# DLRM interaction tower: the border of TensorE's loop moved behind the second pair of lookups

## What was changed

`later_block` is cut in two: `first_pairs(s)` has the lookups of the first four tables, the transposes of the packed features of the tile before, and the first group of transposed rows; `rest_of_block(s)` has all that follows. The first piece of block 1 stands ahead of the loop, a turn of the loop is the rest of block s and the first pieces of block s + 1, and the rest of block 7 stands behind the loop. The loop has six turns instead of seven. The order of TensorE's products, their operands and their waits stay the same, and nothing changes on the other engines.

```diff
--- before.py
+++ after.py
@@ -423,14 +423,22 @@
                 pe.wait_ge(w2_in, 16)
                 layer2(0)
 
-            def later_block(s):
-                for j in range(NM):
+            def first_pairs(s):
+
+                for j in range(4):
                     if j % 2 == 0:
                         wait_lookup(s, j // 2, False)
                     look_up(j, range(VC))
                     if j == 1:
                         turn_feats(T * s - 1, 1)
-                    if j in (3, 5, 7, 9):
+                later_turn(s, 0, 0)
+
+            def rest_of_block(s):
+                for j in range(4, NM):
+                    if j % 2 == 0:
+                        wait_lookup(s, j // 2, False)
+                    look_up(j, range(VC))
+                    if j in (5, 7, 9):
                         later_turn(s, 0, (j - 3) // 2)
                 layer1(T * s - 1, 1)
                 gram(T * s, 0, T * FILLS * s + T + FILLS, PAIRS * s + PAIRS - 1)
@@ -451,8 +459,12 @@
 
             pe.wait_ge(ident_ok, 1)
             first_block()
-            with pe.Fori(1, S) as s:
-                later_block(s)
+
+            first_pairs(1)
+            with pe.Fori(1, S - 1) as s:
+                rest_of_block(s)
+                first_pairs(s + 1)
+            rest_of_block(S - 1)
             end()
 
         @block.scalar
```

## What the kernel has to compute

```python
e = jnp.stack([tbl_0[ids[:, 0]], tbl_1[ids[:, 1]],
...
], axis=1)
sd = jnp.einsum('bfd,bd->bf', sparse_values, dense_features)
ss = jnp.einsum('bfd,bgd->bfg', sparse_values, sparse_values)
iu, ju = jnp.triu_indices(F, k=1)
pairs = ss[:, iu, ju]
z = jnp.concatenate([dense_features, sd, pairs], axis=1)
...
h = jnp.concatenate([z, r_dense_features], axis=1)
h = jnp.maximum(h @ W_top1 + b_top1, 0.0)
h = jnp.maximum(h @ W_top2 + b_top2, 0.0)
y = h @ W_top3
```

## Baseline

| | |
|---|---|
| time, median of 3 runs | 409.64 us (407.13 to 412.58) |
| profiled execution, its own time | 408.96 us |
| its span | 406.8 us |
| TensorE matmul busy | 340.7 us (84%), 6292 instructions |
| TensorE weight load busy | 322.0 us (79%) |
| VectorE busy | 262.1 us (64%) |
| GpSimd busy | 252.2 us (62%) |
| ScalarE busy | 104.2 us (26%) |
| mean granted TensorE clock | 0.954 of full speed |
| chain that ended last | TensorE 76%, issue 10%, VectorE 7% |

### One profiled run, no edit

How to read it: one execution, slowest core, us unless ns; L and a number is a source line. 1 busy time by engine, 2 the same in 40 slices (tenths; PEclk the granted TensorE clock), 3 DMA queues, 4 the chain that set the end, 5 groups by cost and what they waited for, 6 DMA issues and landing times.

```text
span 406.8 us, 14123 instructions
## 1 busy us (share of the span) xinstructions
PE 340.7 (84%) x6292; PEld 322.0 (79%) x6292; DVE 262.1 (64%) x501; ACT 104.2 (26%) x212; POOL 252.2 (62%) x267
## 2 busy tenths in 40 slices
PE   0668486998899994998989996799889998599786
PEld 0668385997799883998989985799779987599675
DVE  4999494794569672496739955199548956090212
ACT  3243330232313240122303231123302332032121
POOL 5787777777777777777675777347675777500000
PEclk9998979999999998899899999699999999699899
DMA  7866643344314424234132333114332333100000
GB/s 224 269 205 203 192 130 93 66 105 101 87 52 105 112 56 89 53 104 112 49 90 61 104 84 87 36 53 104 82 86 66 101 87 88 48 2 0 10 5 1
DMA packets 20157, 36.63 MB, mean 90 GB/s; under 512 B 6125, under 2 KB 9069, under 8 KB 20108
## 3 DMA queue, kind: packets, MB, share of 16 engines
q1 hardware_dynamic: 11788, 18.85, 16.8%
q0 software_dynamic: 8320, 17.06, 16.3%
HBM read 35.88 MB, written 0.01 MB: 88 GB/s over the span
## 4 chain that ended last, share of the span: by engine, by line
PE 76%; issue 10%; DVE 7%; ACT 3%; DMA 3%; SPq 0%; DVEq 0%
PE lk L329 18%; PE lk L331 17%; PE gm L364 13%; PE mx L388 11%; PE mx L398 7%; PE tp L342 7%; DVE onehot L562 4%; PE mx L384 3%; DVE table_lo L548 2%; DMA weights<-in_tbl_dram 2%; ACT eT L481 2%; DMA idb<-in_id_columns_dram 1%; PE mx L375 1%; ACT featsT L488 1%; DVE gram_i L567 1%
## 5 line engine op out<-in xcount | busy, mean ns | idle before, releaser
L307 POOL DMA_INDIRECT rows<-in_tbl_dram,ids_sb x260 | 251.5, 967 | 99.5 <-issue 74.7
L562 DVE TENSOR_SCALAR onehot<-idb,row_of 128x513 fp32r<-128x513 int32 x312 | 205.9, 740 | 47.8 <-PE lk L331 43.2
L329 PE MATMUL lk<-onehot,table_hi 128*128 128x256 f32 x624 | 161.5, 297 | 37.3 <-issue 19.2
L331 PE MATMUL lk<-onehot,table_lo 128*128 128x256 f32 x624 | 157.1, 290 | 0.0
L329 PEld LDWEIGHTS lk<-onehot,table_hi 128*128 128x128 f32 x624 | 124.2, 199 | 31.0 <-issue 30.9
L331 PEld LDWEIGHTS lk<-onehot,table_lo 128*128 128x128 f32 x624 | 123.9, 198 | 8.6 <-issue 8.5
L364 PE MATMUL gm<-eT 128*27 128x27 f32 x4096 | 52.4, 194 | 23.0 <-issue 15.7
L470 ACT ACTIVATE eT<-lk 128x512 f32<-128x512 f32 x39 | 26.2, 671 | 177.6 <-PE lk L331 177.6
L364 PEld LDWEIGHTS gm<-eT 128*27 128x27 f32 x4096 | 43.9, 104 | 31.9 <-issue 29.2
L567 DVE STREAM_TRANSPOSE gram_i<-gm 128x864 f32<-128x864 f32 x16 | 17.3, 1083 | 79.5 <-PE gm L364 79.5
L388 PE MATMUL mx<-featsT,weights 117*128 117x128 f32 x384 | 55.3, 281 | 1.0 <-ACT featsT L488 0.3
(11 more groups left out here) (24 smaller groups left out, 76.8 us busy)
## 6 DMA issues: line engine op xcount, KB each, us to landing
idb<-in_id_columns_dram SPq DMA_DIRECT2D x39, 258.0 KB
weights<-in_tbl_dram SPq DMA_DIRECT2D x10, 512.0 KB, 5.6
rows<-in_tbl_dram,ids_sb POOLq DMA_INDIRECT x260, 6.0
dT<-in_r_dense_features_dram SPq DMA_DIRECT2D x16, 64.0 KB
weights<-in_W_top_dram SPq DMA_DIRECT2D x1, 702.0 KB
weights<-in_W_top_dram SPq DMA_DIRECT2D x1, 512.0 KB, 3.9
h1T<-in_W_top_dram SPq DMA_DIRECT2D x1, 256.0 KB, 8.7
weights<-in_W_top_dram SPq DMA_DIRECT2D x1, 256.0 KB, 2.5
```

What stands on the lines that cost most here:

```text
L307: pool.indirect_dma_start(rows[t % T][:, x - NM0, :], None, tables[f], bass.IndirectOffsetOnAxis(ids_sb[:, t, f:f + 1], 0)).then_inc(rows_ ...
L329: pe.matmul(lk[q % 2][:, h, :], table_hi[:, j, c, :], onehot[q % 3][:, c, BS * h:BS * h + BS], start=(c == 0), stop=False)
L331: last_mm = pe.matmul(lk[q % 2][:, h, :], table_lo[:, j, c, :], onehot[q % 3][:, c, BS * h:BS * h + BS], start=False, stop=(c == VC - 1))
L562: dve.tensor_scalar(onehot[q % 3][:, c, 0:IDP * IDW], idb[n % 2][:, :, 0:IDW], row_of[:, c:c + 1], None, ALU.is_equal).then_inc(onehot_ok, 1)
```

## Measured

Faster: a run takes 7.2% less time than it did.

The kernel after the change takes 379.19 us (median of 4 runs, 376.65 to 382.78), beside 408.38 us for the kernel before. The ratio is 0.9285, with a 95% interval of 0.9187 to 0.9383: faster by about 7%. The profiled execution was the longest of the four, 382.78 us, with a span of 380.6 us.

The account below looks back on a forecast made before the run. The prediction took TensorE to bound the kernel, with only the border able to pay. It summed 409.6 - 7 (dear border) - 4 (covered gaps) - 1.9 (loop entry) + 3 (new gaps) to about 400 us, range 393 to 410.

Parts of the forecast that it names:

- That TensorE alone bounds the loop, and that only the border can pay: Whole loop: TensorE busy 340.7 of 406.8 us, waiting for no other engine worth naming, so only the border pays.
- dear border: Jump back into blocks 3, 5 and 7 with TensorE standing still; about 7 us each, three of them 20.
- the dear border is a jump whose code is no longer at hand, and the gap two matmuls later the next piece: Ahead of block 3: 4.09 us gap read as a jump to absent code, 2.21 us as the next piece arriving.
- five jumps back would alternate as six had, cheap first, so that two stay dear: Loop borders: six turns have five jumps back; alternating cheap first, two are dear instead of three, minus 7 us.
- the covered gap of 2: Second gap, two matmuls behind the jump: covered by slow lookups after the change, minus 4 us for two borders.
- one dear border fewer saves 7 us: Loop borders: two dear jumps back instead of three, at about 7 us each, minus 7 us.
- 3 us of gaps would turn up in the Gram products: Set against the gain: gaps turning up elsewhere, in the Gram products above all, plus 3 us.
- The slow clock: Lookups after a dear border's second gap: half pace for some 2.5 us, about 1.2 us more.
- The way to the other side: All five jumps back dear, 5 to 7 us each, Gram gaps every block: about 418 us; slower by over 2% 0.09.

## Review

### Why the kernel became faster, and why the prediction was wrong

**The cause.** TensorE's code is fetched in pieces of 256 instructions, 16 KB each, and in this kernel eight of them stayed at hand. The loop's body has 1621 instructions. Before the change its first instruction stood at slot 249 of a piece, so the body reached 78 instructions into an eighth piece. In every second turn TensorE came to a dear jump: a packet starts 0.4 to 1.4 us ahead of the standstill (155.9, 250.5 and 343.4 us), while ahead of the cheap borders none starts in the last 3 us, and nine packets follow each other through the turn, one more than the eight pieces that the body touches. I read the one too many as a ninth piece, asked for from the eighth, that takes the place of the piece with the loop's head; the jump back then has to fetch the body anew. Which piece a packet holds, the trace does not say. The change put 145 more instructions ahead of the loop. That moved the head to slot 138; the body ends in its seventh piece, and nothing is fetched in five turns, where the kernel before fetched nine pieces in block 3. What shows that the head's slot decides: with the old border, the seven turns and nothing changed but the head's slot, the kernel took 376.05 us at slot 144 and, in one run, 406.1 us at slot 224; the kernel before takes 409.91 us in that comparison, and the changed one took 379.19 us. The other way round, the changed kernel took 382.14 us, in one run, with its head at slot 168, where it just fits seven pieces, and 436.34 us at slot 224.

The page "Runtime: NRT & Kernel Launch", of the Trainium skill, section "Instruction fetch mechanics", gives 128 KiB for TensorE, refilled in blocks of 16 KiB or 256 instructions; the trace agrees, by gaps that stand multiples of 256 instructions apart and by eight pieces that stay. The same section says that a taken branch leads to a fetch when its target isn't in the current window of two pages. By that rule each jump back over six pieces would have to fetch; the measurement differs and decides: five jumps back in 214 us with no packet of q8, TensorE's instruction queue.

I had forecast 400 us, in a range of 393 to 410; measured were 379.19. Step by step:

**That TensorE alone bounds the loop, and that only the border can pay:** right in kind. VectorE stayed at 262.1 us busy, and it was gaps of TensorE that went. But the gain was not the border's alone.

**That the dear border is a jump whose code is no longer at hand, and the gap two matmuls later the next piece:** right. The packets of the instruction queue start at 155.9, 156.0 and 160.7 us, around the two gaps of 4.09 and 2.21 us. With the changed kernel's head placed at slot 224 the second gap moved to 32 instructions behind the jump, where the next piece then begins.

**That five jumps back would alternate as six had, cheap first, so that two stay dear:** this step failed, and it is the one that misplaced the sum. I took the alternation for a property of the loop. It hangs on where the body ends: moved from the eighth piece into the seventh, with the border where it was, no jump was dear. By the reading above a jump was dear when a ninth piece had been asked for ahead of it, and with the end in the seventh piece no ninth comes up. The two dear borders that I kept in the sum, at 5 us each (7 less the covered gap of 2), were not there. I also looked at the new placement only for the gap two matmuls behind the jump, and never counted how many pieces the body touches, though the trace of the kernel before has the gaps and packets for that count.

**That one dear border fewer saves 7 us:** right for that exchange, one dear border against a straight last block. With six turns and the last block straight, at the old border, where two dear ones are left, the kernel took 402.49 us beside 409.91; 409.6 - 7 is 402.6. It was too low as the cost of a dear turn against one that fetches nothing: between slot 224, with three dear borders, and slot 144, with none, lie 30 us, so 10 us each. Three dear turns at 10 us off 409.6 us are 379.6, and 379.19 was measured.

**That 3 us of gaps would turn up in the Gram products:** wrong in sign. They fell from 15.7 to 11.9 us, because gaps in the Gram products come from fetching, and turns that fetch nothing have none. **The slow clock** behind a dear border was counted as 1.2 us for the one border saved; in the turns from the second on all of it went, and matmul busy fell from 340.7 to 335.5 us. What stays of gaps in the Gram products stands in code that runs for the first time, among it 2.48 and 2.47 us in the unrolled last block.

**The way to the other side,** every jump back dear, with 418 us: it exists, and is worse than I priced it. With the head at slot 224 all five were dear and the kernel took 436.34 us, 53 us for a turn. I had given a turn 5 to 7 us for it and the trace shows 11: two gaps around the border, about 4 us in the Gram products, and 4 us of slower products.

**Border position itself:** the new place of the border changes the time by little in its own right. Old and new border with no fetching turns took 376.05 and 379.19 us; the two straight-code gaps of the unrolled last block, 2.5 us each, could make the difference, but the intervals of the two ratios (0.9129 to 0.9349 and 0.9187 to 0.9383) overlap, so it isn't settled.

**Left open:** what decides whether the ninth piece is asked for, in a body that reaches into the eighth. Reach alone does not: a body that went 7 instructions in was free of gaps in the profiled execution (380.16 us), while its four times spread to 406.35 us; one that went 55 in was dear at every jump, while with the old border a body 53 in (head at slot 224) and the kernel before, 78 in, were dear at every second one only. The bodies at the two borders differ in what stands ahead of the jump, layer 2 or lookups and transposes, so timing is the likely reason; that is not shown. How long TensorE's sequencer has to stay in the eighth piece was not measured.

### What to carry to other kernels

When a loop on TensorE shows gaps at its border that alternate, look at the instruction queue's packets before the work around the border: count the body's instructions, find the slot of its first one from where gaps repeat, and see how many pieces of 256 the body and the piece behind it take. If that comes to one more than stay at hand (nine here, where eight stay), shifting the loop's head by some slots may gain all that a rebuilt loop gains, and any later edit ahead of the loop can lose it again, so the placement is worth fixing by hand, clear of the bound.

### What the runs showed of the hardware

- Eighty slots of placement, with the same instructions, were worth 30 us of 406 (376.05 and 406.1 us), and 56 slots at the other border 54 us (382.14 and 436.34 us); 406.1 and 382.14 are single runs.
- Eight pieces of 16 KB stayed at hand for TensorE for over 200 us: a body that touched eight ran five turns in 210 us without a packet, in the profiled execution of 380.16 us. Where a turn was dear, nine packets were fetched in it. "Advanced Engine Details and Errata" in the Trainium skill, section "ISA Cache", gives 128 KB for TensorE and lines of 16 KB, with which the trace agrees; it also says "Only 2 cache lines!", which does not hold for TensorE here.
- After a standstill of 4.09 and 2.21 us the granted clock was 0.50, that is 1.2 GHz, from 160 to 165 us, and the products came every 0.21 us instead of every 0.12. Before the fall TensorE had done nothing for 4.09 us:

```profile
160.00:163.00 3.00, 0.79 (x2) 0.72 (x3) 0.00 (x0) 0.00 (x0) 2.12 (x3) 0.50 0.19 49
163.00:165.00 2.00, 1.65 (x8) 1.65 (x8) 0.00 (x0) 0.00 (x0) 1.66 (x2) 0.50 0.28 72
```
